# Reordering the last attention steps, the last two groups' routing and the first expert tiles of a fused audio tower

**Profile.** One profiled execution on the slowest core, in us unless ns is written; L12 is line 12 of the kernel. 1 busy time (PEld: TensorE's weight loads), 2 busy tenths in 40 slices (PEclk: granted clock), 3 DMA queues, 4 the chain that ended last, 5 costly groups with the idle time before them and its releaser, 6 DMA issues.

```text
span 277.1 us, 8986 instructions
## 1 busy us (share of the span) xinstructions
PE 240.4 (87%) x2852; PEld 201.9 (73%) x2852; DVE 180.9 (65%) x679; ACT 165.2 (60%) x405; POOL 145.3 (52%) x275
## 2 busy tenths in 40 slices
PE   3999789999999999999999969879589449999970
PEld 3846567788888778878777746779489339999970
DVE  3997554687977787787889876757446025566550
ACT  3974255777667766666765666566247035777730
POOL 8101833245577676876777435474425734455451
PEclk9999999999999999999999999999989958999995
DMA  4110399000001101101101135221144234331100
GB/s 116 32 50 0 101 350 302 15 2 2 2 22 38 38 25 35 38 21 38 37 23 36 38 80 136 75 57 51 51 115 137 87 92 134 87 88 36 32 4 0
DMA packets 14461, 18.20 MB, mean 66 GB/s; under 512 B 3991, under 2 KB 10555, under 8 KB 14416
## 3 DMA queue, kind: packets, MB, share of 16 engines
q1 hardware_dynamic: 10976, 11.23, 14.3%
q0 software_dynamic: 3296, 6.00, 7.4%
q10 hardware_dynamic: 144, 0.41, 0.5%
HBM read 10.58 MB, written 7.54 MB: 65 GB/s over the span
## 4 chain that ended last, share of the span: by engine, by line
PE 59%; DVE 10%; issue 10%; POOL 5%; another core or an unknown queue 5%; ACT 4%; DMA 2%; ACTq 1%; DVEq 1%; POOLq 1%; SPq 1%
PE psB L1148 10%; PE psS L1248 6%; PE psS L1164 6%; PE psO L1291 5%; PE psS L1174 4%; POOL out L442 4%; PE psB L1238 4%; DVE nmax L944 3%; PE psB L1132 3%; PE psU L1281 2%; PE psO L1269 2%; PE psO L1238 2%; PE psB L1154 2%; PE psU L1275 2%
## 5 line engine op out<-in xcount | busy, mean ns | idle before, releaser
L442 POOL DMA_INDIRECT out<-y_out,sidx x38 | 37.1, 976 | 38.4 <-issue 18.9
L944 DVE TENSOR_REDUCE nmax<-psS 121x8 f32<-121x968 f32 x32 | 37.2, 1164 | 15.3 <-PE psS L1174 13.9
L883 DVE TENSOR_SCALAR hT<-psS,b1T 128x128 f32<-128x128 f32 x76 | 23.4, 347 | 34.2 <-PE psS L1248 21.4
L1248 PE MATMUL psS<-xgT,W_tile 128*128 128x128 f32 x304 | 43.2, 288 | 0.0
L435 POOL DMA_INDIRECT region_d<-rows,pos x32 | 34.6, 1083 | 15.7 <-issue 10.2
L607 ACT ACTIVATE PT<-psS 121x968 f32<-121x968 f32 x32 | 31.3, 978 | 16.9 <-DVE nmax L944 14.7
L1248 PEld LDWEIGHTS psS<-xgT,W_tile 128*128 128x128 f32 x304 | 39.5, 203 | 0.1
L570 ACT ACTIVATE hT<-psS,b1T 128x128 f32<-128x128 f32 x76 | 23.9, 365 | 23.9 <-PE psS L1248 14.1
L1238 PE MATMUL psB<-W_sb,hT 128*128 x168 | 23.7, 286 | 10.0 <-ACT hT L570 7.0
L1238 PEld LDWEIGHTS psB<-W_sb,hT 128*128 128x128 f32 x168 | 21.2, 198 | 10.8 <-issue 10.8
L555 ACT ACTIVATE W_tile<-W_sb 128x512 f32 x38 | 24.0, 632 | 6.0 <-issue 3.0
(11 more groups left out here) (261 smaller groups left out, 536.9 us busy)
## 6 DMA issues: line engine op xcount, KB each, us to landing
xg<-region_d SPq DMA_DIRECT2D x38, 129.0 KB, 2.0
W_sb<-in_L_ffn_W SPq DMA_DIRECT2D x1, 2048.0 KB, 9.5
region_d<-pads SPq DMA_DIRECT2D x1, 1032.0 KB, 7.0
out<-y_out,sidx POOLq DMA_INDIRECT x38
b_bc<-in_L_ffn_b SPq DMA_DIRECT2D x1, 512.0 KB, 5.1
region_d<-rows,pos POOLq DMA_INDIRECT x32
xs<-in_x ACTq DMA_DIRECT2D x1, 402.5 KB, 3.7
edge_i<-in_L_attn_edge_index SPq DMA_DIRECT2D x1, 64.0 KB, 4.2
```

The lines of the kernel that those rows point to most:

```text
L442: pool.indirect_dma_start(out, bass.IndirectOffsetOnAxis(sidx[:, s:s + 1], 0), y_out[:, u, :], None, bounds_check=N - 1, oob_is_err=False) ...
L944: dve.tensor_reduce(nmax[0:L, :].rearrange("p (j c) -> p j c", c=HB)[:, :, HD + 1:HD + 3], score_half(0), AX.X, ALU.max, negate=True).then ...
L1248: ins = pe.matmul(psS[:, c // 2 * 2 + s % 2, c % 2 * 128:(c % 2 + 1) * 128], W1_tile[:, s % 2, c * 128:(c + 1) * 128], xgT[:, s % 2, :], s ...
```

**Starting point.**

| | before |
|---|---|
| median of the runs | 279.34 us (279.23 to 279.57) |
| profiled execution, its own time | 278.87 us |
| its span in the profile | 277.1 us |
| TensorE matmuls busy | 240.4 us, 87% of the span |
| TensorE weight loads busy | 201.9 us, 73% |
| VectorE busy | 180.9 us, 65% |
| ScalarE busy | 165.2 us, 60% |
| GpSimd busy | 145.3 us, 52% |
| chain that ended last | PE 59%, DVE 10%, issue 10%, POOL 5%, another core or an unknown queue 5% |
| HBM traffic over the span | 18.20 MB, mean 66 GB/s |

**Computes.**

```python
h = tdnn(x)                                  # relu, batch norm: (32, 121, 128)
h = h + attention(layernorm(h))              # 8 heads of 16, a bias for each key column, per batch element
xf = layernorm(h)
logits = xf @ Wr + br
idx = top_k(logits, 1)                       # gate is softmax of one value: 1
for e in range(8):
    oe = relu(xf @ W1[e] + b1[e]) @ W2[e] + b2[e]      # 128 -> 512 -> 128
    out = out + where(idx == e, gate * oe, 0)
h = h + out
```

**Change tried.** On GpSimd one row scatter fewer stands ahead of the statistics of the last batch element, and a drain stands behind one of the output scatters. On ScalarE the copies of W1 for the first two tiles leave step 31, and each later copy within the attention steps stands behind the tile's ReLU in place of ahead of it. On VectorE `early_rows` moves from the end of step 29 into step 30; the experts, ranks and places of groups 6 and 7 move to earlier steps, and `finish_rows` follows its own tile by one step rather than two. The tables of the rest are made in tiles 5, 6 and 8 in place of 7, 8 and 9. TensorE's order follows.

```diff
...
                     rstd2(t - 4)
             for t in range(B, STEPS):
                 if t == B + 3:
-                    for b in range(done, B - 5):
+                    for b in range(done, B - 6):
                         scatter_rows(b)
-                    done = B - 5
+                    done = B - 6
                 if has(t, 4):
                     rstd2(t - 4)
                 while done < B and scatter_step(done) <= t:
...
                 if s < ALONG + 2:
                     pool.wait_ge(f_y, s + 7)
                 scatter_out(s)
+                if s == NT - 14:
+                    pool.drain()
 
 
         @block.scalar
...
                 p, even = t // 2, t % 2 == 0
                 if t == 0:
                     xT_copy(1, psO)
-                if t == B - 1:
-                    act.wait_ge(r_eid, 1)
-                    act.wait_ge(l_ffn, 48)
-                    W1_copy(0)
-                    W1_copy(1)
                 if not even and p + 1 < NP:
                     q_copy(p + 1, psB[:, 0, :])
                 if even and p > 0 and p + 3 < NP:
...
             xgT_copy(0)
             turned_copy(B - 4)
             act.wait_ge(f_b1T, 1)
+            exponent(B - 1)
+            sums_copy(B - 2)
+            scaled_rows(B - 5)
+            xgT_copy(1)
+            act.wait_ge(r_eid, 1)
+            act.wait_ge(l_ffn, 48)
+            W1_copy(0)
             for t in range(B, STEPS):
                 s = t - B
-                if has(t, 1):
-                    exponent(t - 1)
                 if s > 0:
-                    W1_copy(s + 1)
-                if has(t, 2):
-                    sums_copy(t - 2)
-                if t == B:
-                    scaled_rows(t - 5)
-                xgT_copy(s + 1)
+                    if has(t, 2):
+                        sums_copy(t - 2)
+                    xgT_copy(s + 1)
                 relu(s)
                 if has(t, 3):
                     turned_copy(t - 3)
-                if t > B and has(t, 5):
+                W1_copy(s + 1)
+                if s > 0:
                     scaled_rows(t - 5)
 
             for s in range(ALONG, NT1 - 1):
...
                 dve.wait_ge(s_nT, t + 1)
                 dve.tensor_tensor(qm[:, :, :], qT[:, p % 2, :, t % 2 * L:t % 2 * L + L],
                                   psU[:, 0:L].unsqueeze(1).to_broadcast([128, 2, L]), ALU.add).then_inc(s_qm, 1)
+                if t == COUNT + 4:
+                    early_rows()
                 if even and p + 2 < NP:
                     squares1(p + 2)
                 for g in range(NG):
...
                     early_tiles()
                 if t == COUNT + 1:
                     early_experts()
-                if t == COUNT + 3:
-                    early_rows()
 
             dve.wait_ge(l_ffn, 48)
             dve.wait_ge(f_b1T, 1)
...
                 if has(t, 3):
                     dve.wait_ge(s_P, t - 3)
                     divided(t - 3)
-                if has(t, 3) and has(t, 4):
+                if t == B + 2:
+                    rows_picked(NG - 2)
+                    row_places(NG - 2)
+                if t == B + 3:
+                    dve.wait_ge(s_P, B)
+                if has(t, 4):
                     first_sublayer(t - 4)
-                if s >= 2:
-                    finish_rows(s - 2)
+                if t == B + 4:
+                    experts(NG - 1)
                 ffn_relu(s, e)
                 e_next = tile_expert(s + 1)
-                for g in range(NG):
-                    if ranked(g) == t < STEPS - 1:
-                        places(g)
-                if has(t, 4) and not has(t, 3):
-                    dve.wait_ge(s_P, t - 3)
-                    first_sublayer(t - 4)
-                    ffn_resid(s, e)
-                for g in range(NG - 1):
-                    if ranked(g) - 1 == t:
-                        experts(g)
-                if has(t, 3) or not has(t, 4):
-                    ffn_resid(s, e)
+                if t == B + 2:
+                    expert_seen(NG - 2)
+                if t == B + 4:
+                    expert_seen(NG - 1)
+                    rows_picked(NG - 1)
+                    row_places(NG - 1)
+                ffn_resid(s, e)
+                if s > 0:
+                    finish_rows(s - 1)
+                if t == B:
+                    experts(NG - 2)
                 e = e_next
-            finish_rows(ALONG - 2)
-            experts(NG - 1)
 
             def rest_tiles():
 
...
                 e = e_next
                 finish_rows(s - 1)
                 if s == ALONG:
-                    expert_seen(NG - 1)
-                    rows_picked(NG - 1)
-                    row_places(NG - 1)
-                if s == ALONG + 2:
                     rest_tiles()
+                if s == ALONG + 1:
+                    rest_rows()
                 if s == ALONG + 3:
-                    rest_rows()
-                if s == ALONG + 4:
                     dve.wait_ge(r_mask, 3)
                     dve.tensor_copy(row0[0:1, NT1:NT], psU[0:1, 64:64 + NT2]).then_inc(r_row, 1)
                     dve.tensor_copy(eid[0:1, NT1:NT], psU[0:1, 32:32 + NT2]).then_inc(r_eid, 1)
...
                     output(t - 4)
                 if has(t, 2):
                     weigh(t - 2)
+                if t == B + 2:
+                    pe.wait_ge(s_oT, B - 1)
+                    pe.wait_ge(s_OTs, B)
+                    rank_rows(NG - 2)
                 pe.wait_ge(f_xT, s + 1)
                 transpose_rows(s + 1)
+                if t == B + 3:
+                    pe.wait_ge(s_h1, B - 1)
+                    pe.wait_ge(s_on, B)
+                    output(B - 1)
                 ffn_first(s)
-                if has(t, 4) and not has(t, 3):
-                    pe.wait_ge(s_h1, t - 4)
-                    output(t - 4)
-                for g in range(NG):
-                    if ranked(g) == t < STEPS - 1:
-                        pe.wait_ge(s_oT, t - 3)
-                        pe.wait_ge(s_OTs, t - 2)
-                        rank_rows(g)
-                if has(t, 3) and has(t, 2):
-                    pe.wait_ge(s_OTs, t - 1)
+                if has(t, 3):
+                    if t == B + 2:
+                        pe.wait_ge(r_pick, NG - 1)
+                    pe.wait_ge(s_OTs, min(t - 1, B))
                     turn(t - 3)
                 ffn_second(s - 1, e)
-                if has(t, 3) and not has(t, 2):
-                    for g in range(NG):
-                        if B <= ranked(g) <= t:
-                            pe.wait_ge(r_pick, g + 1)
-                    turn(t - 3)
 
             pe.wait_ge(s_h1, B)
             pe.wait_ge(s_oT, B)
+            rank_rows(NG - 1)
             for s in range(ALONG, NT1):
                 pe.wait_ge(f_xT, s + 1)
                 if s < NT1 - 1:
                     transpose_rows(s + 1)
                 ffn_first(s)
-                if s == ALONG + 1:
-                    rank_rows(NG - 1)
-                if s == ALONG + 2:
+                if s == ALONG:
                     pe.wait_ge(r_seen, NG)
                     pe.wait_ge(r_pick, NG)
                     pe.matmul(psU[:, 0:E], ones_bf[0:L, :], seen[0:L, NG, :], start=True, stop=True).then_inc(r_cnt, 1)
-                ffn_second(s - 1, tile_expert(s - 1))
-                if s == ALONG + 4:
+                if s == ALONG + 3:
                     pe.wait_ge(r_pos, NG)
                     pe.wait_ge(r_slots, 6)
                     pe.transpose(psU[0:1, 32:32 + NT2], place[0:NT2, 0:1], ident[0:NT2, 0:NT2]).then_inc(r_mask, 1)
                     pe.wait_ge(r_again, 1)
                     pe.transpose(psU[0:1, 64:64 + NT2], place[0:NT2, 1:2], ident[0:NT2, 0:NT2]).then_inc(r_mask, 1)
                     pe.matmul(psU[:, 128:128 + NT2], ones_bf[0:NT2, :], again[0:NT2, :], start=True, stop=True).then_inc(r_mask, 1)
-            ffn_second(NT1 - 1, tile_expert(NT1 - 1))
+                ffn_second(s - 1, tile_expert(s - 1))
             pe.wait_ge(r_eid, 2)
             transpose_rows(NT1)
+            ffn_second(NT1 - 1, tile_expert(NT1 - 1))
             for s in range(NT1, NT):
                 ffn_tile(s, NT)
             ffn_second(NT - 1, tile_expert(NT - 1))
```

**After the run.** The edit cost 0.99% of the run time.

The changed kernel took 283.43 us (median of 23 runs), the kernel before 280.87 us beside it (23 runs on the same chips). The ratio is 1.0099, 95% interval 1.0076 to 1.0123: slower by 1%. The profiled execution took 282.73 us, with a span of 281.0 us against 277.1.

What follows compares the result with a forecast made beforehand. TensorE was taken to end the chain between about 165 and 205 us, with holes; 1.2 + 0.7 + 0.5 and about 1 us of low clock made 3.4 us off, so 276.0 us, range 271.0 to 280.5.

Steps and rivals of the forecast that it cites:

- taking the two copies out of step 31: Step 31, ScalarE: moving the W1 copies out of this step gives about 0.5 us.
- The other terms: Between about 165 and 205 us: 1.2 us from the residual-sum wait, 0.7 from the rest's first load, about 1 from low clock.
- The residual sum: At 176.9 us the second product waits 1.16 us for the previous tile's residual sum; a step earlier, the wait goes.
- The last group's places: Last group's scatters, from 190.53 us after 3.69 us waiting for places: earlier experts, ranks and places bring them forward about 5 us.
- the 0.69 us wait at the junction: Load of the first tile of the rest: with its tables a tile earlier, the 0.69 us wait goes.
- The low clock: First product after 198.08 us takes 2.05 us against about 1.06; two such groups cost some 2 us, about 1 won back.
- The nameless waits: ScalarE's waits of 4.91 and 5.57 us, no releaser named: taken for code loading, they should stay, at other places.
- strongest counter-case: Nameless waits, 3 to 5.6 us long, meet loads and scatters brought forward and become one more of 5.6 us: about 281.6 us.

**Why the prediction was wrong.**

It said 276.0 us, faster by 3.4. The kernel became slower by 1% (283.43 against 280.87 us).

**The main cause is the W1 copy of the first expert tile.** The prediction counted about 0.5 us for taking the two copies out of step 31, and put the place where they go at nothing: that is the step that failed. The removal did work: with ScalarE's new order alone in the old kernel, the last attention step's transpose of the maxima came 0.70 us earlier, at 165.34 us in place of 166.04, and with the whole change at 164.77. But the copy of tile 0, 0.63 us on ScalarE, then stood behind the last exponent and the copy of tile 1's rows, ended at 170.47 us, and the first expert product waited 1.75 us for it. TensorE's clock fell to half from 172.4 to 179.2 us, and by tile 2 the kernel was 4.1 us behind. In step 31 the copy had been hidden under the attention; right ahead of the first expert product it was on the path. With this one copy put back the ratio went from 1.0099 (1.0076 to 1.0123) to 1.0019 (0.9972 to 1.0067). With the new order of ScalarE alone in the old kernel it was 1.0220 (1.0169 to 1.0271, four executions), and with all else changed and ScalarE's order left as it was, 1.0043 (1.0007 to 1.0079).

The traces, one execution of each kernel, show the same from the first score product of step 0 on, in us:

| kernel | to tile 0's first product | from there to tile 11's | TensorE idle in the second stretch | half clock in it |
|---|---|---|---|---|
| before | 134.25 | 35.90 | 7.75 | 3.4 |
| changed | 135.50 | 38.47 | 7.05 | 10.2 |
| changed, tile 0's copy put back | 134.92 | 36.11 | 7.35 | 3.5 |
| changed, ScalarE's old order | 135.00 | 34.38 | 5.41 | 4.0 |
| before, ScalarE's new order | 135.61 | 39.55 | 7.20 | 13.7 |

Of the 3.8 us that the change loses by tile 11, 1.25 lie ahead of the first expert product and 2.6 behind it; there TensorE idles no more than before, and what has grown is the time at half clock. That the 1.75 us wait alone brings the low clock is not shown: with the copy put back the clock was low for 3.4 us ahead of the first product, with no wait longer than 0.91 us near it.

**The other terms would not have made up 3.4 us either.** Without the late copy the time is that of the kernel before, not 1% under it. By the table the rest of the change takes off 1.2 us by tile 11 beside ScalarE's new order and 0.8 us beside the old one. The times do not add up that way: with the old order the kernel measured 0.4% slower than before, not faster. Why is open, and so is what the W1 copies of the later tiles cost behind their ReLUs (1.7 us by the table, nothing by the times).

**The residual sum.** The 1.16 us wait for it was to go, and it went; so did one of 1.84 us at 184.59 us that the prediction did not list. But TensorE's idle time from tile 0 to tile 11 fell only from 7.75 to 7.05 us, for other waits came: 0.81 us for the W1 copy of tile 4, and 0.64, 0.90 and 2.08 us between 189 and 196 us. The term counted a wait that goes as time that is won.

**The last group's places.** They were to bring the last scatters forward by 5 us; the last was issued at 193.73 us in place of 194.50. The places hang on the logits of the last batch element, which were ready at 186.24 us in place of 185.11; from there the places took 2.66 us, to 188.90. With the logits at their old time they would have been ready at 187.77 (an estimate from these numbers), 1.9 us before the 189.65 of the kernel before, so 5 us were never there. The tables, one tile earlier in the order, were ready at 202.81 us in place of 201.14: VectorE came to them 3.0 us later, behind two nameless waits of 2.66 and 2.32 us while GpSimd issued row scatters. So the first load of the rest came later, not earlier, and the 0.69 us wait at the junction became 1.08 and 0.65 us.

**The low clock.** The prediction wanted about 1 us back from it. Instead 6.8 us at half clock came at 172.4 us, and the 3.4 us that the kernel before has at tile 10 stayed, now at tile 7. No term of the sum held a new wait, let alone slow products behind it. The Trainium skill, "TensorE: Matmul & The Clock Gate", Part 1, has the array's clock at 1.2 or 2.4 GHz, by how busy the array has been; the clock records here agree, with 0.5 and 1.0 alone.

**The nameless waits.** The prediction took them for code loading, and its strongest counter-case was one more of them, for 281.6 us. That the two long ones would stay was right: TensorE waits 4.00 and 4.00 us in the kernel before, 4.05 and 4.04 us in the changed one. One more did come, 2.49 us of TensorE behind the new drain, but the end of the kernel gives that back and the loss stands without the drain; that the measured time is not far from 281.6 is luck. The reading as code loading was wrong: in the kernel before the instruction queues move nothing between 216 and 231 us, where the second long wait lies. The waits appear where GpSimd issues indirect scatters one behind another, and what is late is TensorE's semaphore updates. In the kernel before, a transpose of rows that ended at 214.65 us by the profile has its update at 219.99 us. The first product of tile 16 ended at 215.54 us by the profile and has its update at 225.73 us; the ReLU that waits for it starts at 225.86. The Trainium skill, "Perfetto Trace Analysis", in its summary of the profiler window per engine, says that a matmul's end in the profile is estimated; that fits a profile that shows TensorE done and names no releaser. Whether the matmuls ended late or only their updates came late, these runs do not show. That the scatters are at work, they do: with nothing changed but the scatters' spacing, the two waits of 4 us became seven of at most 1.04 us, and the time stayed the same (1.0015, 0.9974 to 1.0056). How the scatters delay the updates was not tried.

**The drain** was in no term. It is an even trade: the last drain fell from 7.1 to 2.9 us, and the scatters that piled up behind the early drain cost TensorE as much (a wait of 2.49 us, and an estimated 1.7 us, half of the 3.4 us at half clock behind it). Alone in the old kernel it measured 1.0017 (0.9981 to 1.0052), and taken out of the changed one it left the loss standing at 1.0149 (1.0081 to 1.0217, four executions).

**What to carry to other kernels.**

When work is moved off a busy stretch, price it where it lands: a 0.63 us copy that was hidden under one stage can be the operand that opens the next, and TensorE's wait can be paid again in products at half clock behind it. Do not count a wait that goes as time won before you have looked at which wait ends last once it is gone: here two waits for the residual sum went, 3.0 us together, and TensorE's idle time fell by 0.7 us. When several engines wait together and the profile can name no releaser, look at what GpSimd issues at that moment before blaming code loading. Spreading a burst of scatters thinned its waits, from 8.00 us in two to 6.24 us in seven, and gained no time, so check the end of the kernel too before counting a gain.

**What the runs showed of the hardware that was not expected.**

- While GpSimd issued indirect scatters 1.28 us apart, semaphore updates of TensorE came 3 to 10 us after the ends that the profile gives its matmuls. TensorE's waits were 4.00 and 4.00 us by eight scatters, 0.57 to 1.04 us by groups of three.
- A drain on GpSimd took longer the more indirect DMAs it had behind it: 7.10 us at the end of 70 scatters, 2.90 us after 13 since the drain before. After 57 it took 6.01 us in the changed kernel and 6.42 us in the old one with the drain alone; a line through the first two gives 2.90 + 44 x 4.20 / 57 = 6.1 us, an estimate.
- The same wait of 1.75 us at tile 0 was followed by 6.8 us at half clock in the changed kernel and by 3.4 us in the old one with ScalarE's new order.
